# Reading the comparison steps of two one-hot loops from a PSUM bank in place of SBUF, in a four-layer graph network on one core

## The chip, the cores and the metric

The kernel runs on one core of a Trainium2 chip. The metric is the device time of one launch in microseconds. The engines are called by the names of the profile: PE (TensorE matmul), PEld (its weight load), DVE (VectorE), ACT (ScalarE), POOL (GpSimd), SP (SyncE, which here only issues DMAs).

## The reference, cut to what matters

Four graph layers run over the same 200,000 edges and 12,500 nodes with 32 features; before each one `x` is normalised and rectified.

```
edge_index = stack([src, dst])
h = relu(layernorm(x));  x = x + L0(h, src, dst)             # mean of h[src] over dst, concat, matmul, relu
h = relu(layernorm(x));  x = x + L1(h, edge_index)           # attention: softmax of q[dst].k[src] by dst
h = relu(layernorm(x));  x = x + L2(h, edge_index, edge_attr)# edge MLPs, summed by dst and by src, node MLP
h = relu(layernorm(x));  x = x + L3(h, edge_index)           # attention with softmax by src
```

Every layer needs edges in the order of a node id: sums by `dst` (layers 0, 1, 2) and by `src` (layers 2, 3). The kernel makes both orders itself by a counting sort: it counts how many edges each node has, and finds the position of every edge among those of its node.

## The kernel before, in words

The 200,704 edge slots (padded) are held as 128 partitions of `NC` = 1568 columns. A node id is split into its low seven bits (`low`, 128 values) and the rest (`high`, `NB` = 98 values). For a few columns at a time, DVE compares `low` with the numbers 0 to 127 and `high` with 0 to 97, and so writes two one-hot tiles, A and B, in bfloat16 (class `Hots`, method `make`, L156 to L160). PE multiplies A by B, column by column, and so accumulates the 128 x 98 table of counts. The numbers 0 to 127 that the ids are compared with, called steps here, stand in the SBUF tile `iox`, in bfloat16, each repeated eight times side by side, so that the compare reads them densely.

There are four users of `Hots`, and they are named by their tiles:

- `hist0`: the first histogram (of `dst`), 8 columns at a time, 196 times, at the start of the program.
- `rank0`: the ranking of `dst`, 4 columns at a time, 392 steps. In step t DVE makes A and B (L158, L159), a third one-hot `rank0O` of the edges of the step (L298, an int16 row compared with the partition's number), converts the last positions to integers (L302), multiplies what PE found by B (L305) and sums it (L308). PE and ACT hand a 128 x 98 running table to and fro, column by column, between (L358, L320).
- `hist1`: the second histogram (of `src`), 8 columns at a time, made in every second step of the `rank0` loop by the same engines.
- `rank1`: the ranking of `src`, in the same way as `rank0`, in the next stage.

**The rank0 stage.** As soon as a group of four columns has its positions, POOL issues four indirect DMAs (L572), each of which scatters 128 records of one column to their sorted place `rec` in DRAM. There are 1568 of them. The records wait in four slot buffers of 28 columns (7 steps each); DVE may start on the next 28 columns only when all the scatters that read the buffer four before have landed (the wait ahead of L592). SP brings the edge attributes into the slots and zeroes DRAM arrays beside it. The stage ends when the last scatter has landed.

**The rank1 stage.** POOL gathers, by 1568 indirect DMAs (L824), the source rows of layer 0 in the sorted order, in 28 pieces of 56 columns and three buffers. When a piece has landed DVE converts a mask into a PSUM bank (L847), runs 32 prefix-sum scans over the piece (L675), and then does 16 steps of `rank1` from the third piece on. The stage ends when the last piece is scanned and stored. Layers 1 to 3 follow, each with 1568 indirect DMAs on POOL as well (L965, L1239, L1247).

What sets the order is the program order on each engine and semaphores between engines; nothing else schedules the work. The PSUM bank array is called `banks` in the profile, `psum[0]` to `psum[7]` in the code. In the rank0 stage banks 0 to 6 are in use by the loops and bank 7 by one small matmul after them; in the rank1 stage bank 1 holds the mask in its first 56 columns.

Of the kernel before, what the change touches and what calls it, by code (L numbers as in the profile page):

```python
# [8 lines left out]
ALU = mybir.AluOpType  # L9
# [4 lines left out]
P = 128  # L14
NB = (N + P - 1) // P
# [10 lines left out]
GC = 4  # L26
HG = 8
# [13 lines left out]
def gnn_kernel(nc, x, src, dst, edge_attr, W0, b0, Wq, Wk, Wv, Wo, W1f, b1f, W2f, b2f, W1b, b1b, W2b, b2b,  # L41
               W1n, b1n, W2n, b2n, w3, fc_w, fc_b, bias3, out):
    ctx = ExitStack()
    with ctx:
# [43 lines left out]
        psum = [banks[:, i, :] for i in range(8)]  # L88

        def chained(eng, name):  # L90
            s, n = sem(name), [0]

            def link(ins):
                n[0] += 1
                ins.then_inc(s, 1)
                eng.wait_ge(s, n[0])
            return link
# [24 lines left out]
        iof = sb("iof", [P, P], F32)  # L122
        iox = sb("iox", [P, P, HG], BF16)
# [21 lines left out]
        peak = sb("peak", [P, HEADS], F32)  # L145
        tailb = sb("tailb", [P, D], F32)

        class Hots:


            def __init__(self, name, c, low, high, depth, columns):
                self.low, self.high, self.depth, self.columns = low, high, depth, columns
                self.A = [sb(f"{name}A{u}", [P, P, columns], BF16, c) for u in range(depth)]
                self.B = [sb(f"{name}B{u}", [P, NB, columns], BF16, c) for u in range(depth)]

            def make(self, dve, g):  # L156
                u, n, at = g % self.depth, self.columns, slice(g * self.columns, (g + 1) * self.columns)
                dve.tensor_tensor(self.A[u][:, :, :], self.low[:, at].unsqueeze(1).to_broadcast([P, P, n]), iox[:, :, 0:n], ALU.is_equal)  # L158
                return dve.tensor_tensor(self.B[u][:, :, :], self.high[:, at].unsqueeze(1).to_broadcast([P, NB, n]), iox[:, 0:NB, 0:n],  # L159
                                         ALU.is_equal)  # L160

            def count(self, pe, g, bank, first, last):
# [254 lines left out]
        with Scope() as c:  # L417
            idso = [sb(f"idso{k}", [P, NC], I32, c) for k in range(2)]
            low = [sb(f"low{k}", [P, NC], BF16, c) for k in range(2)]
            high = [sb(f"high{k}", [P, NC], BF16, c) for k in range(2)]  # L420
            hots0 = Hots("rank0", c, low[0], high[0], 4, GC)
            hots1 = Hots("hist1", c, low[1], high[1], 2, HG)
            with Scope() as c1:
                low32 = sb("low32", [P, NC], I32, c1)
                lowf = sb("lowf", [P, NC], F32, c1)
                turned0 = Lows("lows0", c1, 0, lowf, 5)
                hist0 = Hots("hist0", c1, low[0], high[0], 3, HG)
                high32 = sb("high32", [P, NC], I32, c1)
                ioi = sb("ioi", [P, P], I32, c1)
                iopi = sb("iopi", [P, 1], I32, c1)  # L430
# [101 lines left out]
            with nc.Block() as block:  # L532
                @block.sync
                def _(sp):
                    sp.wait_ge(s_zeros, 2)
                    for s in range(SL):
                        u = s % RECS
                        rank0.sp_row(sp, s)
                        if s >= RECS:
                            sp.wait_ge(s_put[u], s // RECS * (16 * SC))  # L540
                        at = slice(s * SC, (s + 1) * SC)
                        sp.dma_start(slots[u][0:EFULL, :, 2:RW], ea_v[:, at, :]).then_inc(s_attr[u], 16)
                        n = min(SC, max(EPART - s * SC, 0))
                        if n:
                            sp.dma_start(slots[u][EFULL:EFULL + 1, 0:n, 2:RW], ea_r[:, s * SC:s * SC + n, :]).then_inc(s_attr[u], 16)
                        for z in range(2 * s, 2 * s + 2):
                            sp.dma_start(spread[0:ER, :].rearrange("(p z c) w -> z p c w", z=ZP, c=14)[z], zeros[:, :, :]).then_inc(s_zeroed, 16)
                        if s == 12:
                            sp.wait_ge(norm0.s_done, 1)
                            sp.dma_start(by_node(table0), Hs[:, 0:NB, :]).then_inc(s_table0, 16)  # L550
                    for z in range(14):
                        sp.dma_start(spread3[0:ER, :].rearrange("(p z c) w -> z p (c w)", z=14, c=NC // 14)[z],
                                     zeros[:, :, :].rearrange("p c w -> p (c w)")[:, 0:NC // 14 * HEADS // 2 * 2]).then_inc(s_zeroed, 16)
                    sp.wait_ge(s_table0, 16)
                    sp.wait_ge(s_zeroed, (2 * SL + 14) * 16)

                def attr_total(s):
                    u, total = s % RECS, 0
                    for i in range(u, s + 1, RECS):
                        total += 32 if EPART > i * SC else 16  # L560
                    return total

                @block.gpsimd
                def _(pool):
                    for s in range(SL):
                        u = s % RECS
                        pool.wait_ge(s_attr[u], attr_total(s))
                        pool.wait_ge(s_named, s + 1)
                        for g in range(s * SG, (s + 1) * SG):
                            pool.wait_ge(rank0.pos, g + 1)  # L570
                            for j in range(g % SG * GC, (g % SG + 1) * GC):
                                pool.indirect_dma_start(rec, bass.IndirectOffsetOnAxis(ap=place[u][:, j:j + 1], axis=0),  # L572
                                                        slots[u][:, j, :], None).then_inc(s_put[u], 16)
                    for u in range(RECS):
                        pool.wait_ge(s_put[u], SL // RECS * (16 * SC))

                @block.vector
                def _(dve):
                    link = chained(dve, "chain_rank0")
                    dve.memset(zeros[:, :, :], 0.0).then_inc(s_zeros, 1)  # L580
                    for u in range(RECS):
                        ins = dve.memset(slots[u][:, :, :], 0)
                    ins.then_inc(s_zeros, 1)
                    dve.wait_ge(s_zeros, 2)
                    for t in range(GR + 4):
                        if t < GR and t % SG == 0:
                            s = t // SG
                            if s >= RECS:
                                dve.wait_ge(s_put[s % RECS], s // RECS * (16 * SC))
                            at = slice(s * SC, (s + 1) * SC)  # L590
                            for w, k in ((0, 1), (1, 0)):
                                ins = dve.tensor_copy(slots[s % RECS][:, :, w:w + 1], idso[k][:, at].unsqueeze(2))  # L592
                            ins.then_inc(s_named, 1)
                        rank0.dve_step(dve, t)
                        if t < GR and t % 2:
                            g = t // 2
                            if g >= 2:
                                dve.wait_ge(s_hist1, g - 1)
                            hots1.make(dve, g).then_inc(s_hot1, 1)
                        if t == 30:  # L600
                            norm0.dve_first(dve, link)
                        if t == 40:
                            norm0.dve_second(dve, link)
                    dve.wait_ge(s_hist1, HR)
                    node_tables(dve, s_counts1, s_sums1, link, 1, psum[1][:, 0:NB], psum[6][:, 0:NB], psum[7][:, 0:NB], c)

                @block.scalar
                def _(act):
                    for t in range(GR + 1):
                        rank0.act_step(act, t)  # L610
                        if t == 35:
                            norm0.act(act)

                @block.tensor
                def _(pe):
                    rank0.pe_seed(pe)
                    for t in range(GR + 1):
                        rank0.pe_step(pe, t)
                        if t < GR and t % 2:
                            g = t // 2  # L620
                            pe.wait_ge(s_hot1, g + 1)
                            hots1.count(pe, g, psum[1], g == 0, g == HR - 1).then_inc(s_hist1, 1)
                    table_sums(pe, s_counts1, s_sums1, 1, 6)
# [149 lines left out]
        with Scope() as c:  # L773
# [5 lines left out]
            low32 = sb("low32_b", [P, NC], I32, c)  # L779
            high32 = sb("high32_b", [P, NC], I32, c)  # L780
            lowf = sb("lowf_b", [P, NC], F32, c)
            hots = Hots("rank1", c, low, high, 4, GC)
            turned1 = Lows("lows1", c, 1, lowf, 6)
            order0 = Order("order0", c, 0)
            rank1 = Rank("rank1", c, 1, hots, lambda g: turn[:, g * GC:(g + 1) * GC])
# [10 lines left out]
            with nc.Block() as block:  # L796
# [32 lines left out]
                def _(dve):  # L829
# [9 lines left out]
                    dve.memset(keep[0][:, 0:1], 0.0)  # L839
                    link(dve.tensor_tensor(keep[0][:, 1:NC], near[0][:, 1:NC], near[0][:, 0:NC - 1], ALU.is_equal))  # L840
                    order0.dve_second(dve, link, psum[1])
                    for i in range(PC):
                        dve.wait_ge(s_got0[i % 3], (i // 3 + 1) * (16 * CW))
                        if i:
# [680 lines left out]
```

## Time and profile before

| | us |
|---|---|
| median of 3 runs | 14025.32 |
| lowest and highest | 14010.37, 14027.51 |
| profiled execution, device time | 14021.11 |
| its span | 14019.3 |
| POOL busy | 9829.8 (70%) |
| PE busy | 5475.0 (39%) |
| DVE busy | 5074.0 (36%) |
| ACT busy | 2297.9 (16%) |

Times in the trace count from the start of the span. The rank0 stage lies from about 347 to 2442 us, the rank1 stage from about 2455 to 4462 us. A timeline row gives the start, the duration, the engine, the line, the operation, what it writes and reads, and in brackets how long the engine sat idle before it and what released it. On DVE one instruction starts while the last is still counted, by some 0.08 us, so durations of neighbours overlap a little. The idle time of an engine is put down to a releaser; "issue" means that it waited for nothing that the profile shows.

### The profile page before, as it was taken

How to read it: one execution, taken by the hardware profiler on the slowest of the kernel's cores; microseconds unless marked ns; L12 is line 12 of the kernel's file. 1: busy time of each engine (PE TensorE's matmuls, PEld its weight loads, DVE VectorE, ACT ScalarE, POOL GpSimd, SP SyncE). 2: the span in 40 equal slices, each digit the busy share in tenths (PEclk: the TensorE clock that was granted, in tenths of full speed). 3: DMA queues.
4: the chain of work that ended last, by engine and by line, in shares of the span. 5: the costliest groups of instructions: out<-in, count | busy, mean ns of one | idle time of the engine just before them, and what ended most of it. 6: DMA issues, size and time to landing. Idle time of an engine off the chain costs nothing. (4 is left out here: it accounts for less than half of the span.)

```text
span 14019.3 us, 93708 instructions
## 1 busy us (share of the span) xinstructions
PE 5475.0 (39%) x26613; PEld 3895.1 (28%) x26940; DVE 5074.0 (36%) x16503; ACT 2297.9 (16%) x6585; POOL 9829.8 (70%) x10211
## 2 busy tenths in 40 slices
PE   8888885266663200000024655555455310000002
PEld 6776664144442100000012333333233200000002
DVE  7655453355553133333211010101010242655552
ACT  0433332144442000000011111111111000000000
POOL 0777777777777577777667777777777636777773
PEclk9555555677776555555555555555555555555555
DMA  0222221222221122222111111111111233222221
GB/s 12 60 58 50 53 50 46 82 56 56 58 56 36 31 55 55 55 55 55 31 34 33 27 33 27 33 27 33 27 33 24 73 103 32 68 71 72 72 72 49
DMA packets 902039, 685.58 MB, mean 49 GB/s; under 512 B 670168, under 2 KB 827992, under 8 KB 894360
## 3 DMA queue, kind: packets, MB, share of 16 engines
q1 hardware_dynamic: 571948, 487.82, 11.8%
q0 software_dynamic: 326560, 191.43, 8.3%
q8 instruction: 223, 3.65, 0.1%
q14 instruction: 288, 2.36, 0.1%
q10 hardware_dynamic: 3020, 0.32, 0.0%
HBM read 373.74 MB, written 305.14 MB: 48 GB/s over the span
## 5 line engine op out<-in xcount | busy, mean ns | idle before, releaser
L572 POOL DMA_INDIRECT rec<-slot,place x1568 | 1585.4, 1011 | 855.6 <-issue 460.2
L824 POOL DMA_INDIRECT got<-table,far x1568 | 1515.4, 966 | 494.8 <-issue 477.4
L965 POOL DMA_INDIRECT l1got<-table,far x1568 | 1496.4, 954 | 500.5 <-issue 500.5
L1247 POOL DMA_INDIRECT flow<-message,turn x1568 | 1503.7, 959 | 488.5 <-issue 477.6
L965 POOL DMA_INDIRECT l3got<-table,far x1568 | 1481.8, 945 | 499.8 <-issue 499.8
L1239 POOL DMA_INDIRECT comb<-table,far x1568 | 1481.7, 945 | 477.7 <-issue 477.7
L1055 PE MATMUL banks<-fix_diag,ones 128*128 128x512 f32 x4 | 4.1, 1141 | 4315.3 <-DVE fix_diag L1079 4315.3
L1055 PEld LDWEIGHTS banks<-fix_diag,ones 128*128 128x128 f32 x4 | 1.0, 311 | 4316.0 <-DVE fix_diag L1079 4316.0
L1318 PE MATMUL banks<-ident,comb 128*80 128x128 f32 x1568 | 393.1, 407 | 1917.4 <-DMA comb<-table,far 1917.4
L1272 DVE COPY message<-far 128x56 int32<-128x56 int32 x28 | 7.4, 263 | 3047.3 <-DMA flow<-message,turn 3047.3
L361 PE MATMUL banks<-rank0base,rank0Of 128*128 128x98 f32 x3136 | 1045.6, 440 | 0.0
L1318 PEld LDWEIGHTS banks<-ident,comb 128*80 128x80 f32 x1568 | 288.6, 202 | 1972.6 <-issue 1940.3
L361 PEld LDWEIGHTS banks<-rank0base,rank0Of 128*128 128x128 f32 x3136 | 818.6, 320 | 0.0
L1021 DVE TENSOR_TENSOR_SCAN l3out<-banks,tail,l3out 128x56 f32<-128x56 f32 x3564 | 804.9, 311 | 1.0
L361 PE MATMUL banks<-rank1base,rank1Of 128*128 128x98 f32 x3136 | 771.1, 335 | 0.0
L1333 PE MATMUL banks<-w,hid 128*128 128x64 f32 x3136 | 740.0, 414 | 0.0
L1333 PEld LDWEIGHTS banks<-w,hid 128*128 128x128 f32 x3136 | 668.1, 314 | 242.4 <-issue 242.4
L1324 PE MATMUL banks<-feat,wflow 80*128 80x512 f32 x784 | 722.7, 1023 | 0.0
L361 PEld LDWEIGHTS banks<-rank1base,rank1Of 128*128 128x128 f32 x3136 | 602.0, 238 | 0.0
L1289 ACT ACTIVATE feat<-banks 80x512 f32<-80x512 f32 x392 | 232.5, 593 | 2059.0 <-PE banks L1318 2057.5
L1123 DVE TENSOR_TENSOR l1near<-l1near,l1got 128x1792 f32<-128x1792 f32 x28 | 57.0, 2036 | 1287.0 <-DMA l1got<-table,far 1287.0
L358 PE MATMUL banks<-rank1B,rank1A 128*128 128x98 bf16 x1568 | 411.2, 262 | 188.0 <-ACT rank1base L320 160.8
(313 smaller groups left out, 13396.5 us busy)
## 6 DMA issues: line engine op xcount, KB each, us to landing
sums<-l3out SPq DMA_DIRECT2D x28, 3808.0 KB, 11.4
rank0row<-lows SPq DMA_DIRECT2D x56, 896.0 KB
rank1row<-lows SPq DMA_DIRECT2D x56, 896.0 KB
sums<-l1out SPq DMA_DIRECT2D x28, 1120.0 KB, 4.2
spread<-zeros SPq DMA_DIRECT2D x126, 224.0 KB
came<-flow SPq DMA_DIRECT2D x28, 952.0 KB, 6.7
rec<-slot,place POOLq DMA_INDIRECT x1568
got<-table,far POOLq DMA_INDIRECT x1568
```

Of the source, the lines that this page charges most:

```text
L358: pe.matmul(psum[0][:, 0:NB], A[:, :, j], B[:, :, j], start=False, stop=False, skip_group_check=True)\
L361: pe.matmul(R, self.Of[h % 2][:, j, :], self.base[n % 2][:, :], start=True, stop=False, skip_group_check=True)
L572: pool.indirect_dma_start(rec, bass.IndirectOffsetOnAxis(ap=place[u][:, j:j + 1], axis=0), slots[u][:, j, :], None).then_inc(s_put[u], 16)
L824: pool.indirect_dma_start(got[i % 3][:, j, :], None, table0, bass.IndirectOffsetOnAxis(ap=far[0][:, i * CW + j:i * CW + j + 1], axis=0))\
L965: pool.indirect_dma_start(self.gots[i % 2][:, j, :], None, self.table, bass.IndirectOffsetOnAxis(ap=far[self.k][:, i * CW + j:i * CW + j + ...
L1021: ins = dve.tensor_tensor_scan(out[:, :, f], self.fall[u][:, :, h], out[:, :, f], 0.0 if i == 0 else tail[:, f:f + 1], ALU.mult, ALU.add)
L1239: pool.indirect_dma_start(comb[i % 2][:, j, 0:D], None, table2, bass.IndirectOffsetOnAxis(ap=far[0][:, i * CW + j:i * CW + j + 1], axis=0))\
L1247: pool.indirect_dma_start(flow, bass.IndirectOffsetOnAxis(ap=turn[:, at:at + 1], axis=0), message[(i - 1) % 2][:, j, :], None).then_inc(s_ ...
L1289: act.activation(feat[t % 2][:, :], psum[t % 2][0:FW, :], ACT.Copy).then_inc(s_feat, 1)
L1318: ins = pe.transpose(psum[t % 2][0:FW, j * P:(j + 1) * P], comb[u][:, t % PG * GC + j, :], ident[:, :])
L1324: pe.matmul(psum[2 + h % 2][:, :], wflow[:, :], feat[h % 2][:, :], start=True, stop=True).then_inc(s_hidden, 1)
L1333: ins = pe.matmul(bank[:, j * 2 * D:(j + 1) * 2 * D], hid[o % 2][:, j * P:(j + 1) * P], w2[:, :], start=False, stop=True, skip_group_check ...
```

## The change

The compares of `rank0`, `hist1` and `rank1` read the steps from a 128 x 128 float32 region of PSUM (the last quarter of bank 7 in the rank0 stage, of bank 1 in the rank1 stage), each number spread over the 4 or 8 columns by a broadcast, in place of the bfloat16 tile `iox` in SBUF. `hist0` goes on reading `iox`. One copy of 128 x 128 numbers into the bank is added at the start of the rank0 stage, and one ahead of the loop of the rank1 stage. No other instruction is added, removed or moved.

```diff
+        steps_bank = [psum[7][:, 3 * P:4 * P], psum[1][:, 3 * P:4 * P]]
+
+        def sbuf_steps(n):
+            return iox[:, :, 0:n]
+
+        def bank_steps(k):
+            return lambda n: steps_bank[k].unsqueeze(2).to_broadcast([P, P, n])
+
         class Hots:
-            def __init__(self, name, c, low, high, depth, columns):
-                self.low, self.high, self.depth, self.columns = low, high, depth, columns
+            def __init__(self, name, c, low, high, depth, columns, steps):
+                self.low, self.high, self.depth, self.columns, self.steps = low, high, depth, columns, steps
...
-                dve.tensor_tensor(self.A[u][:, :, :], self.low[:, at].unsqueeze(1).to_broadcast([P, P, n]), iox[:, :, 0:n], ALU.is_equal)
-                return dve.tensor_tensor(self.B[u][:, :, :], self.high[:, at].unsqueeze(1).to_broadcast([P, NB, n]), iox[:, 0:NB, 0:n],
+                dve.tensor_tensor(self.A[u][:, :, :], self.low[:, at].unsqueeze(1).to_broadcast([P, P, n]), self.steps(n), ALU.is_equal)
+                return dve.tensor_tensor(self.B[u][:, :, :], self.high[:, at].unsqueeze(1).to_broadcast([P, NB, n]), self.steps(n)[:, 0:NB, :],
                                          ALU.is_equal)
...
-            hots0 = Hots("rank0", c, low[0], high[0], 4, GC)
-            hots1 = Hots("hist1", c, low[1], high[1], 2, HG)
+            hots0 = Hots("rank0", c, low[0], high[0], 4, GC, bank_steps(0))
+            hots1 = Hots("hist1", c, low[1], high[1], 2, HG, bank_steps(0))
...
-                hist0 = Hots("hist0", c1, low[0], high[0], 3, HG)
+                hist0 = Hots("hist0", c1, low[0], high[0], 3, HG, sbuf_steps)
...
                     link = chained(dve, "chain_rank0")
+                    link(dve.tensor_copy(steps_bank[0], iof[:, :]))
                     dve.memset(zeros[:, :, :], 0.0).then_inc(s_zeros, 1)
...
-            hots = Hots("rank1", c, low, high, 4, GC)
+            hots = Hots("rank1", c, low, high, 4, GC, bank_steps(1))
...
                     order0.dve_second(dve, link, psum[1])
+                    link(dve.tensor_copy(steps_bank[1], iof[:, :]))
                     for i in range(PC):
```

## Rows read from the trace of the kernel before

**Rows 1.** The page: busy time by engine, and POOL in 40 slices.
```profile
PE 5475.0 (39%) x26613; PEld 3895.1 (28%) x26940; DVE 5074.0 (36%) x16503; ACT 2297.9 (16%) x6585; POOL 9829.8 (70%) x10211
...
POOL 0777777777777577777667777777777636777773
```
**Rows 2.** Groups by form, POOL: busy us, mean ns | idle before, releasers.
```profile
L572 POOL DMA_INDIRECT rec<-slot,place x1568 | 1585.4, 1011 | 855.6 <-issue 460.2 <-DMA slot<-in_edge_attr_dram 378.0 <-DVE place L302 17.4
L824 POOL DMA_INDIRECT got<-table,far x1568 | 1515.4, 966 | 494.8 <-issue 477.4 <-DVE near L834 17.4
...
L965 POOL DMA_INDIRECT l3got<-table,far x1568 | 1481.8, 945 | 499.8 <-issue 499.8
```
**Rows 3.** Line L572: duration ns min/median/max, start of the first and last; who waited.
```profile
L572 POOL DMA_INDIRECT rec<-slot,place x1568: 954/959/4928, 379.1 to 2441.1; - x196
...
  DVE slot L592: 425.9, 39
```
**Rows 4.** Lines L824 and L965, in the same form.
```profile
L824 POOL DMA_INDIRECT got<-table,far x1568: 940/945/2739, 2459.5 to 4451.4; - x196
...
L965 POOL DMA_INDIRECT l3got<-table,far x1568: 938/945/1159, 11727.8 to 13708.2; - x196
```
**Rows 5.** Timeline, DVE and POOL in the rank0 stage: the first stretched scatters.
```profile
385.32 0.68 DVE L158 TENSOR_TENSOR hist1A<-low,iox 128x1024 bf16<-128x1024 bf16 x1
...
385.65 1.19 POOL L572 DMA_INDIRECT rec<-slot,place  x1 [0.31 <-issue]
...
387.01 0.35 DVE L298 TENSOR_SCALAR rank0O<-rank0row,iop 128x512 bf16<-128x512 int16 x1
...
387.14 1.07 POOL L572 DMA_INDIRECT rec<-slot,place  x1 [0.30 <-issue]
```
**Rows 6.** Timeline, the last stretched gather of the rank1 stage.
```profile
4408.73 0.36 DVE L159 TENSOR_TENSOR rank1B<-high_b,iox 128x392 bf16<-128x392 bf16 x1
...
4408.82 1.07 POOL L824 DMA_INDIRECT got<-table,far  x1 [0.30 <-issue]
```
**Rows 7.** Groups by form, DVE: the compares, and instructions that read a PSUM operand.
```profile
L305 DVE TENSOR_TENSOR rank0prod<-banks,rank0B 128x392 f32<-128x392 f32 x392 | 220.8, 563 | 463.3 <-PE banks L362 463.3
...
L1446 DVE TENSOR_TENSOR l3out<-l3got,banks 128x7168 f32<-128x7168 f32 x28 | 213.4, 7621 | 28.1 <-ACT l3out L979 28.1
...
L158 DVE TENSOR_TENSOR rank0A<-low,iox 128x512 bf16<-128x512 bf16 x392 | 164.3, 419 | 22.3 <-DMA rank0row<-lows 22.3
...
L159 DVE TENSOR_TENSOR rank0B<-high,iox 128x392 bf16<-128x392 bf16 x392 | 139.6, 356 | 0.0
...
L158 DVE TENSOR_TENSOR hist1A<-low,iox 128x1024 bf16<-128x1024 bf16 x196 | 133.5, 681 | 0.0
...
L159 DVE TENSOR_TENSOR hist1B<-high,iox 128x784 bf16<-128x784 bf16 x196 | 109.5, 559 | 0.0
...
L1012 DVE TENSOR_TENSOR l3arg<-l3arg,banks 128x224 f32<-128x224 f32 x28 | 10.8, 386 | 1.0
```
**Rows 8.** Waits in 600 to 900 us: total, times, longest.
```profile
DVE rank0prod L305 <- PE banks L362: 122.9, 65, 2.2
```
**Rows 9.** Timeline, DVE: starts of rounds of 28 columns in the rank0 stage.
```profile
643.12 0.41 DVE L592 COPY slot<-idso 128x28 int32<-128x28 int32 x2
...
869.57 0.27 DVE L592 COPY slot<-idso 128x28 int32<-128x28 int32 x2
...
907.87 0.28 DVE L592 COPY slot<-idso 128x28 int32<-128x28 int32 x2 [6.20 <-DMA rec<-slot,place]
```
**Rows 10.** Timeline, DVE in the rank1 stage: the start of pieces 7 and 24.
```profile
3029.87 0.22 DVE L847 CAST banks<-keep 128x56 f32<-128x56 bf16 x1 [12.09 <-DMA got<-table,far]
...
4240.20 0.22 DVE L847 CAST banks<-keep 128x56 f32<-128x56 bf16 x1 [10.80 <-DMA got<-table,far]
```
**Rows 11.** Windows within piece 7: length, busy by engine, granted clock, DMA.
```profile
3037.00:3059.00 22.00, 18.66 (x104) 15.19 (x107) 14.15 (x44) 9.55 (x30) 16.72 (x18) 0.50 0.31 97
3060.00:3089.00 29.00, 23.60 (x189) 16.18 (x191) 19.41 (x55) 17.50 (x55) 21.99 (x24) 1.00 0.18 45
```

## The prediction

> **What bounds the kernel now.** I read the page first: POOL is the busiest engine by far, 70% against 39% for PE and 36% for DVE, and its 40 slices are level from the second on [rows 1]. Then I took the two stages that the change touches, by POOL's groups. In the rank0 stage the 1568 scatters take 1011 ns each, and apart from one wait of 378.0 us before the first of them POOL idles only by "issue", 460.2 us, and 17.4 us under DVE's name, which is what the same gap of 0.3 us comes to where a new group begins [rows 2]. In the rank1 stage the gathers take 966 ns each, and 477.4 of 494.8 us of idle time are "issue" [rows 2]. So both stages last as long as POOL's string of indirect DMAs. The other engines wait for it: DVE waits 425.9 us for scatters to land [rows 3], and at every piece of the rank1 stage 10.8 us or more for the gathers [rows 10].
>
> The second thing to see is that POOL's DMAs are not equal. In rank0 the least is 954 and the median 959 ns, but the mean is 1011 [rows 2, 3]; in rank1 940, 945 and 966 [rows 2, 4]; in layer 3 least, median and mean are 938, 945 and 945 [rows 2, 4]. A tail of long ones costs 1568 x 57 ns = 89 us in rank0 and 1568 x 26 ns = 41 us in rank1, counted from the least. The timeline says what they wait for. The scatter at 385.65 took 1.19 us, 0.24 over the usual 0.95. Take that from its end with some 0.12 us for its own first part, and it was held to about 386.00, where hist1A, begun at 385.32, ends (385.32 + 0.68). The one at 387.14 is 0.12 too long and was held to 387.36, the end of rank0O (387.01 + 0.35) [rows 5]. The gather at 4408.82 is 0.13 too long, and rank1B ends at 4409.09 [rows 6]. I put every stretched row (over 0.03 us too long) to the DVE instruction that ended when it was released. From the first [rows 5] to the last [rows 6] they are: hist1A 69 rows with 24.4 us, hist1B 97 with 23.4, rank0A 69 with 9.4, rank0B 44 with 7.0, in all 64.2 us in rank0; rank1A 88 with 17.0 and rank1B 97 with 13.6, in all 30.6 us in rank1; rank0O 113 with 11.8 us and rank1O 21 with 1.7. The few others, some 10 us, lie on instructions that stay as they are. The constant first part came out as 0.11 to 0.13 us in each of these classes. That is a lock: POOL's DMA needs something about 0.12 us after its start that a DVE compare holds until it ends.
>
> **What the change does to POOL.** The compares get one operand from PSUM. DVE instructions of that form are in the trace. L1446 has one SBUF and one broadcast PSUM operand and takes 7621 ns, 28 times [rows 7], in layer 3, where POOL gathers all the while: its longest gather there is 1159 ns and its mean 945 [rows 2, 4]. A lock over 7.6 us would make rows several us long. In rank0 itself, 302 scatters had their point of 0.12 us inside L305 (one operand from PSUM) or L308, and none of those was stretched. So I take all 64.2 + 30.6 = 94.8 us as freed; the bounds are 0 and 94.8.
>
> What is left is O (L298), which isn't changed. In rank0 its 113 hits are what chance gives (392 x 0.35 us / 1.26 us between two of POOL's DMAs = 109); in rank1 it had only 21, because a gather that has just been held by A or B does not meet O right behind them. With A and B out of the way rank1O should come to what rank0O has, about 12 us: +10 us. The bounds are 0 (hits as now) and +25 us (each hit loses half of 0.35 us in both stages: 2 x 109 x 0.175 = 38, less the 13.5 of now).
>
> **What it costs DVE.** The nearest rows with a PSUM operand are L305, 392 elements in 563 ns, and L1012, 224 in 386 ns: 1.05 ns per element [rows 7]. The compares of now go from 559 ns for 784 to 681 for 1024 elements: 0.51 ns per element [rows 7]. By the first slope 512 elements take 689 ns, 784 take 976 and 1024 take 1228. So A goes from 419 to 689 (+270), B from 356 to 563 (+207), hist1A from 681 to 1228 (+547), hist1B from 559 to 976 (+417). A step gets +0.48 us, and in rank0, with half a hist1 in each, +0.96 us. Bounds: 0, if the rate stays as it is, and these. I take these: 374 us more for DVE in rank0 (392 x 0.96) and 187 in rank1.
>
> Is that covered? In rank0, while DVE is not held by the slots, a round of 7 steps takes (869.57 - 643.12) / 7 = 32.4 us, 4.6 us a step [rows 9], and DVE waits for PE 65 times with 122.9 us, 1.9 us in every step [rows 8]. So PE and ACT set that pace and 0.96 us fits in DVE's 1.9. POOL wants 28 x (1.011 + 0.294) = 36.5 us for the round now (0.294 = 460.2 / 1568) and about 35.0 without the stretching. The chain at 32.4 stays faster, so from 907.87 us on DVE goes on waiting for POOL as it does now [rows 9]. If the cover were gone, up to (35.0 - 32.4) / 7 = 0.37 us a step would still be free. In rank1 a piece has 16 steps, so +7.6 us at most, and DVE now waits 10.8 us or more for the next piece [rows 10], of which POOL's faster piece takes about 1.1. Most of the 0.48 us hides behind PE there too. One thing could eat the rest: in piece 7 PE's granted clock is 0.50 (its lower level, 1.2 GHz) for the first 22 us after the scans and 1.00 after that, PE having been busy [rows 11]. I count on no change of that.
>
> The two copies cost about 0.3 us each (128 elements at the slope above, with the same fixed part). The first is on the path to the first row load; the second is behind waits.
>
> **Sum.** 14021.1 - 64.2 - 30.6 + 10 + 0.3 = 13936.6 us for the profiled execution. It was 4.2 us below the median of the three runs; I forecast 13938, between 13936.6 and 13940.8.
>
> **A rule against it.** The stretched rows above end with `tensor_tensor` instructions, 464 of them. The Trainium skill, page "SBUF — State Buffer", section "Who interferes with whom", holds that a `tensor_tensor` with both inputs in SBUF takes only the read side of a port pair shared by DVE and POOL, and that it does not stall a DMA whose descriptors POOL makes, since those need the write side (it marks this as inferred). By that the 94.8 us would not come, and the sum would be 14021.4. This case's trace speaks against the inference: 464 stretched DMAs ending 0.12 us behind the compare. The same section says that an instruction with at most one SBUF input, outside the two-port modes, does not contend, which the 302 unstretched scatters bear out.
>
> **Rivals.**
>
> 1. *PSUM does not free POOL, and the longer compares hold it longer.* A lock of length w costs by w squared (chance of a hit times mean rest). Less the 0.08 us by which neighbours on DVE overlap, the four now hold 0.60, 0.48, 0.34 and 0.28 us, and 1.15, 0.90, 0.61 and 0.48 then: factors 3.7, 3.5, 3.2, 2.9. Rank0: 64.2 becomes 223, rank1: 30.6 becomes 94, together +222: 14243 us. It decides as soon as the first operand, still in SBUF, is enough for a lock; the 28 L1446 speak against it. Chance 4%.
>
> 2. *DVE's compares come onto the PE-ACT chain.* If all 0.96 us went into each step, a round would take 32.4 + 6.7 = 39.1 us, 56 rounds 2190 us from about 347 us on, and with POOL's last group of 5 us the stage would end near 2542 in place of 2442: +100, less the 20.6 won in rank1: 14100 us. It decides once more than 0.37 us a step is exposed. The 1.9 us of waiting per step speak against it. Chance 3%.
>
> 3. *Nothing happens to POOL*: a stretch is given back elsewhere, or is tied to something else at the ends of these instructions. Then the time is 14021 and DVE is just busier. The rule above would have this result. Chance 6%.
>
> 4. *Half of it*: O and the compares of the new length meet POOL in some other way, say hold it over the part that the unchanged rate would take. Then 40 to 60 us are won: about 13970. Chance 9%.
>
> **How the numbers follow.** My forecast has 78%. Its own range is 13915 to 13960: 94.8 freed with nothing new on O and the lower of the runs shown, to the full +25 on O and the runs' spread. Rival 4 extends the range to 13975; what is left out is rivals 1 to 3 and the edges. No change that can be measured here is taken as within 0.2%, 28 us. Faster: 78% + 9% = 87%. Same: rival 3, 6%. Slower: rivals 1 and 2, 7%.
>
> **What would show it.** Right: the mean of L572 falls to about 970 ns and of L824 to about 952, their least unchanged; stretched rows end with L298 alone; A and B take some 690 and 563 ns, hist1A and hist1B 1230 and 975; the waits of L305 for PE shrink by about what the compares grow; DVE still waits at L592 and L847. Wrong: stretched scatters that end with L158 or L159; POOL waiting for DVE's `place`; L847 no longer waiting, with POOL held up by the pieces.

## The result, and the profile after

The changed kernel takes 13923.38 us (median of 4 runs, 13918.33 to 13928.52), the kernel before 14024.65 us beside it: a ratio of 0.993, 95% interval 0.9913 to 0.9947. The forecast was 13938 us, in a range of 13915 to 13960 of its own, and to 13975 with rival 4. The profiled execution has a span of 13916.5 us in place of 14019.3.

The page of the changed kernel, as in [rows 1]:
```profile
PE 5456.7 (39%) x26940; PEld 3850.2 (28%) x26940; DVE 5602.5 (40%) x16505; ACT 2294.0 (16%) x6585; POOL 9729.6 (70%) x10211
...
POOL 0677777777776577777577777777777637777773
```
DVE is busy for 528 us more, POOL for 100 us less, and the span is 103 us shorter. That is the whole change in three numbers: the work that grew was covered, the engine that sets the end lost time.

POOL's groups of the changed kernel, which answer to [rows 2]:
```profile
L580 POOL DMA_INDIRECT rec<-slot,place x1568 | 1512.1, 964 | 856.9 <-issue 467.7 <-DMA slot<-in_edge_attr_dram 379.1 <-DVE place L310 10.1
...
L833 POOL DMA_INDIRECT got<-table,far x1568 | 1489.0, 950 | 495.0 <-issue 477.5 <-DVE near L843 17.4
...
L975 POOL DMA_INDIRECT l3got<-table,far x1568 | 1480.5, 944 | 500.1 <-issue 500.1
```
The scatters fell from 1011 to 964 ns in the mean and the gathers of the rank1 stage from 966 to 950, while the untouched gathers of layer 3 stayed at 944. POOL's idle time is what it was. The least and the median did not move, as line L580 shows beside [rows 3]; under it who waited for it:
```profile
L580 POOL DMA_INDIRECT rec<-slot,place x1568: 954/958/4789, 380.3 to 2369.3; - x196
...
  DVE slot L601: 264.3, 31
```
So what shrank is the tail of long DMAs: over the least, 1568 x 57 ns = 89 us of it in the scatters before, 1568 x 10 ns = 16 us now. DVE still waits for scatters, with 264.3 us in place of 425.9, since its rounds are as fast as before and POOL's are faster.

Where a DMA now meets a compare, in the timeline of the changed kernel (beside [rows 5]):
```profile
706.32 1.21 DVE L166 TENSOR_TENSOR hist1A<-low,banks 128x1024 bf16<-128x1024 bf16 x1
706.73 0.96 POOL L580 DMA_INDIRECT rec<-slot,place  x1 [0.30 <-issue]
707.44 0.96 DVE L167 TENSOR_TENSOR hist1B<-high,banks 128x784 bf16<-128x784 bf16 x1
707.99 0.96 POOL L580 DMA_INDIRECT rec<-slot,place  x1 [0.30 <-issue]
```
Both scatters start in the middle of a compare and take the usual 0.96 us. Over the whole trace no stretched row ends with L166 or L167 any more, where 464 did.

The compares themselves, in the changed kernel, beside [rows 7]:
```profile
L166 DVE TENSOR_TENSOR rank0A<-low,banks 128x512 bf16<-128x512 bf16 x392 | 266.3, 679 | 16.8 <-DMA rank0row<-lows 16.8
...
L166 DVE TENSOR_TENSOR hist1A<-low,banks 128x1024 bf16<-128x1024 bf16 x196 | 237.3, 1211 | 0.0
...
L167 DVE TENSOR_TENSOR rank0B<-high,banks 128x392 bf16<-128x392 bf16 x392 | 217.8, 556 | 0.0
...
L167 DVE TENSOR_TENSOR hist1B<-high,banks 128x784 bf16<-128x784 bf16 x196 | 189.1, 965 | 0.0
```
They came out at 679, 556, 1211 and 965 ns, 7 to 17 ns under the 689, 563, 1228 and 976 taken from the PSUM rows. And what hides them, DVE's wait for PE in 600 to 900 us, beside [rows 8]:
```profile
DVE rank0prod L313 <- PE banks L370: 62.6, 65, 1.4
```
It is 0.96 us a step in place of 1.9: the 0.93 us by which DVE's work in a step grew came out of its waiting ((122.9 - 62.6) / 65 = 0.93). In the rank1 stage the least wait for a piece is 9.60 us in place of 10.8 [rows 10]:
```profile
3584.03 0.22 DVE L857 CAST banks<-keep 128x56 f32<-128x56 bf16 x1 [9.60 <-DMA got<-table,far]
```

### The profile page after: what moved, and what is told of

It reads as the page before. It is cut to its first block and busy times, and to the rows that moved or that the text cites. A ratio compares the mean times of both kernels' runs of the same rounds, so it can differ in the third digit from the quotient of the medians.

```text
span 13916.5 us, 94037 instructions
## 1 busy us (share of the span) xinstructions
PE 5456.7 (39%) x26940; PEld 3850.2 (28%) x26940; DVE 5602.5 (40%) x16505; ACT 2294.0 (16%) x6585; POOL 9729.6 (70%) x10211
## 5 line engine op out<-in xcount | busy, mean ns | idle before, releaser
L580 POOL DMA_INDIRECT rec<-slot,place x1568 | 1512.1, 964 | 856.9 <-issue 467.7
L350 PE MATMUL banks<-earlier,identb 128*128 128x512 bf16 x784 | 420.8, 537 | 641.0 <-DVE rank1O L306 545.9
L1133 DVE TENSOR_TENSOR l1near<-l1near,l1got 128x1792 f32<-128x1792 f32 x28 | 56.8, 2028 | 1290.4 <-DMA l1got<-table,far 1290.4
```

Source lines behind the costliest of these rows:

```text
L350: pe.matmul(bank[:, :], identb[:, :], earlier[:, :, :].rearrange("p c e -> p (c e)"), start=True, stop=False, skip_group_check=True)
```

## The experiments

Two sets were run, each of four kernels on one chip. The kernel before took 14037.89 us (median) beside the first set and 14039.83 beside the second. In what follows "stretched" is counted as in the prediction, by matching each long POOL row of the timeline to the DVE row that ended when it was released.

**e1_sbuf_f32: the same slow compares, with both operands in SBUF.**
```diff
         def bank_steps(k):
-            return lambda n: steps_bank[k].unsqueeze(2).to_broadcast([P, P, n])
+            return lambda n: iof[:, :].unsqueeze(2).to_broadcast([P, P, n])
```


> The changed kernel, but the three loops compare with the float32 steps in SBUF (iof, spread over the columns by the same broadcast) in place of the float32 steps in PSUM; the copies into the bank stay. So DVE has the same rate as in the changed kernel (A about 680, B 556, hist1A 1210, hist1B 965 ns), but two operands in SBUF. Theory (a compare with both operands in SBUF holds POOL's next DMA until it ends): the longer compares hold it longer, cost growing with the square of their length, so the stretched DMAs that end with them come to about 220 us in rank0 and 94 us in rank1 in place of 64 and 31 of the kernel before: 14150 to 14260 us. Rival (POOL gains because the compares are slower and fall differently in time, wherever the steps stand): as the changed kernel, 13923 us.

Measured: 14165.83 us, ratio 1.0088 (1.0071 to 1.0104), slower than the kernel before. Its POOL groups, and two of its compares:
```profile
L580 POOL DMA_INDIRECT rec<-slot,place x1568 | 1701.7, 1085 | 856.1 <-issue 453.7 <-DMA slot<-in_edge_attr_dram 378.6 <-DVE place L310 23.8
...
L833 POOL DMA_INDIRECT got<-table,far x1568 | 1537.5, 981 | 494.8 <-issue 477.4 <-DVE near L843 17.4
...
L166 DVE TENSOR_TENSOR rank0A<-low,iof 128x512 bf16<-128x512 bf16 x392 | 267.6, 683 | 18.6 <-DMA rank0row<-lows 18.6
...
L166 DVE TENSOR_TENSOR hist1A<-low,iof 128x1024 bf16<-128x1024 bf16 x196 | 238.1, 1215 | 0.0
```
And the longest scatter held by a compare, in its timeline:
```profile
1347.11 1.22 DVE L166 TENSOR_TENSOR hist1A<-low,iof 128x1024 bf16<-128x1024 bf16 x1
1347.15 2.01 POOL L580 DMA_INDIRECT rec<-slot,place  x1 [0.30 <-issue]
```
The compares are as long as in the changed kernel (683 and 1215 ns against 679 and 1211), and where the scatter at 706.73 went through in 0.96 us, this one was held for 1.06, to the end of the compare. The two kernels differ only in the memory of that operand. So neither the rate nor the place in time of the compares frees POOL; the memory of the second operand does. The rival is out. In size the theory was too high: the stretches by compares came to 193 us in rank0 and 50 in rank1, where 220 and 94 were expected. hist1A holds 183 scatters and hist1B behind it only 3: a DMA held to the end of one compare is past its point by the time the next runs, which the rule by squares, taken for each compare alone, does not know.

**e3_hist1_only and e7_ranks_only: the two halves of the change.**
```diff
# e3_hist1_only
-            hots0 = Hots("rank0", c, low[0], high[0], 4, GC, bank_steps(0))
+            hots0 = Hots("rank0", c, low[0], high[0], 4, GC, sbuf_steps)
...
-            hots = Hots("rank1", c, low, high, 4, GC, bank_steps(1))
+            hots = Hots("rank1", c, low, high, 4, GC, sbuf_steps)
# e7_ranks_only
-            hots1 = Hots("hist1", c, low[1], high[1], 2, HG, bank_steps(0))
+            hots1 = Hots("hist1", c, low[1], high[1], 2, HG, sbuf_steps)
```


> Only hist1 reads its steps from PSUM; rank0 and rank1 read the bfloat16 tile in SBUF as in the kernel before. Theory: the 47.8 us that hist1A and hist1B cost POOL go, the 16 us of rank0A and rank0B and the 31 us of rank1A and rank1B stay within some 20 us, since the DMAs then meet DVE at other moments: 13960 to 13995 us, no stretched scatter ending with hist1A or hist1B. Rival (a DMA freed of one compare is caught by the next, so a part of the change brings little): 14000 us or more, with the stretched scatters that end with rank0A and rank0B at 40 us or more.

> Only rank0 and rank1 read their steps from PSUM; hist1 compares with the bfloat16 tile in SBUF as before: the other half of e3_hist1_only. Theory (each compare costs POOL by itself): the 16 us of rank0A and rank0B and the 31 us of rank1A and rank1B go, the 48 us of hist1A and hist1B stay within 20: 40 to 65 us faster than the kernel before, and rank1's gathers as in the changed kernel (mean 950 ns). Rival (the histogram's compares catch what the ranking's no longer hold): stretched scatters that end with hist1A or hist1B cost 70 us or more, 25 us faster or less.

Measured: e3 13986.51 us, ratio 0.9961 (0.9947 to 0.9975); e7 13975.70 us, ratio 0.9954 (0.9940 to 0.9967). POOL's groups of e3:
```profile
L580 POOL DMA_INDIRECT rec<-slot,place x1568 | 1529.5, 975 | 856.3 <-issue 467.1 <-DMA slot<-in_edge_attr_dram 378.6 <-DVE place L310 10.4
L833 POOL DMA_INDIRECT got<-table,far x1568 | 1525.9, 973 | 494.8 <-issue 477.5 <-DVE near L843 17.3
```
and of e7:
```profile
L580 POOL DMA_INDIRECT rec<-slot,place x1568 | 1559.9, 995 | 856.2 <-issue 468.0 <-DMA slot<-in_edge_attr_dram 378.4 <-DVE place L310 9.8
...
L833 POOL DMA_INDIRECT got<-table,far x1568 | 1488.7, 949 | 495.0 <-issue 477.6 <-DVE near L843 17.3
```
In e3 no stretched row ends with a hist1 compare, rank0A and rank0B still cost 14.6 us and rank1A and rank1B 43.7. In e7 hist1A and hist1B cost 45.2 us, and the gathers of rank1 take 949 ns as in the changed kernel. Against the kernel before beside them e3 is 51 us faster and e7 64 (40 to 65 expected). The halves multiply to 0.9961 x 0.9954 = 0.9915, which is the whole (0.993 at first, 0.9917 when repeated below, inside each other's intervals). Both theories held, and both rivals are out: each half frees what its own compares held. The sizes are not fixed, though: rank1A and rank1B, the same instructions as in the kernel before, cost 43.7 us in e3 in place of 30.6.

**e4_extra1 and e4_extra3: how much cover is left.** One or three more compares per step of rank0, of the form of rank0A, written to a tile that nobody reads.
```diff
+                for x in self.extra:
+                    dve.tensor_tensor(x[u][:, :, :], self.low[:, at].unsqueeze(1).to_broadcast([P, P, n]), self.steps(n), ALU.is_equal)
                 dve.tensor_tensor(self.A[u][:, :, :], ...
```


> The changed kernel with one more compare of the form of rank0A in every step of rank0, written to a tile that nobody reads: some 0.60 us more of DVE per step. Theory (PE and ACT set the pace of a step and DVE has 62.6 us / 65 = 0.96 us of waiting left in it): DVE's wait for PE falls to about 0.36 us a step, the round of 28 columns stays under POOL's 35.5 us, time 13923 us within 10. Rival (DVE is on the chain by now): a round goes from 32.6 to 36.8 us, 56 x 1.3 us over POOL's, 13996 us.

> The changed kernel with three more such compares per step of rank0, some 1.80 us more of DVE. Theory: DVE is busy 4.66 - 0.96 = 3.70 us a step, so with 1.80 more it sets the pace at 5.5 us, 38.5 us a round, and the stage ends near 347 + 56 x 38.5 + 5 = 2508 in place of 2370: about 14060 us, with DVE no longer waiting for scatters and POOL waiting for positions. Rival (DVE runs so far ahead that its time does not count): 13923 us.

Measured: with one 13937.26 us, ratio 0.9927 (0.9907 to 0.9947), as the changed kernel; with three 14038.46 us, ratio 1.0003 (0.9992 to 1.0013), so the whole gain is gone. Neither time is the one expected: the first lies 14 us over 13923, where within 10 was expected, and the second 22 us under 14060. The kernel before was 13 us slower beside them than beside the first measurement, so the ratios are the better comparison. With one, POOL's group, and the wait in 600 to 900 us:
```profile
L583 POOL DMA_INDIRECT rec<-slot,place x1568 | 1510.9, 964 | 857.2 <-issue 471.4 <-DMA slot<-in_edge_attr_dram 379.5 <-DVE place L313 6.1
...
DVE rank0prod L316 <- PE banks L373: 25.3, 53, 0.8
```
With three, the same group, and the product that was L305 in the kernel before, with its wait over the whole stage:
```profile
L583 POOL DMA_INDIRECT rec<-slot,place x1568 | 1505.5, 960 | 969.0 <-issue 445.5 <-DMA slot<-in_edge_attr_dram 378.9 <-DVE place L313 144.7
...
L316 DVE TENSOR_TENSOR rank0prod<-banks,rank0B 128x392 f32<-128x392 f32 x392 | 217.2, 554 | 2.5 <-PE banks L373 2.5
```
With one more, DVE's wait falls from 62.6 to 25.3 us in that window, by 0.57 us a step, and POOL notices nothing. With three DVE waits for PE only 2.5 us in 392 steps, POOL waits 144.7 us for positions, and its string ends at 2475.7 in place of 2370.2 (2508 was expected: a step came to 5.4 us, not 5.5). So rival 2 of the prediction is real, and it begins between 0.6 and 1.8 us a step beyond what the change added.

**e8_after_again, e5_O_psum and e6_more_psum: the other instructions that hold POOL.** e8 is the changed kernel repeated. In e5 the third one-hot reads a PSUM operand too, one column that is copied into the bank at the start of each of the two stages. In e6 the scans of the two attention layers also write to banks 4 to 7, so that the product L1133 (L1123 before) reads one operand there; their masks move to free ends of banks 2 and 3.
```diff
# e5_O_psum
-                    dve.tensor_scalar(self.O[t % 4][...], self.row[s % 2][:, at:at + GC * P], iop[:, 0:1], None, ALU.is_equal)
+                    dve.tensor_tensor(self.O[t % 4][...], self.row[s % 2][:, at:at + GC * P],
+                                      mine_bank[self.k].to_broadcast([P, GC * P]), ALU.is_equal)
# e6_more_psum, besides
-                        ins = dve.tensor_tensor_scan(nr[:, :, f], mask, nr[:, :, f], ...)
+                        ins = dve.tensor_tensor_scan(self.ahead[:, :, f], mask, nr[:, :, f], ...)
...
-                link(dve.tensor_tensor(nr[:, :, :], nr[:, :, :], got[:, :, 0:D], ALU.mult))
+                link(dve.tensor_tensor(nr[:, :, :], ahead, got[:, :, 0:D], ALU.mult))
```


> The changed kernel once more, on the chip and beside the runs of the three that follow: ratio to the kernel before 0.993, some 100 us faster.

> The changed kernel, with the third one-hot (rank0O, rank1O) made by a tensor_tensor of the int16 row in SBUF and the partition's number in PSUM, in place of a tensor_scalar. Theory (what holds POOL is also an instruction with one operand that takes SBUF's second port in a fast form; with a PSUM operand it can't): no stretched DMA ends with it any more, 1.4 us in rank0 and 6.8 us in rank1 less than in the changed kernel; the instruction takes some 680 ns in place of 361, +0.32 us of DVE a step, which is hidden as the 0.60 us of e4_extra1 were: 4 to 12 us faster than the changed kernel beside it. Rival (POOL is held by any reading of the row): the stretches grow with the length of the instruction, to 15 us or more, and the time stays or rises by 5 to 20 us.

> e5_O_psum, and in the two attention layers the scans over the gathered start rows write to four PSUM banks in place of SBUF, so that the product with the gathered rows (l1near, 28 instructions of 2028 ns with two SBUF operands) reads one operand from PSUM. Theory: the stretched gathers of layer 1 that end with this product (27 rows, 15.9 us in the changed kernel's trace) go, and the 4 us of l1arg stay: 15 to 27 us faster than the changed kernel. Rival (layer 1 does not end with POOL's string): only e5's part comes, 4 to 12 us.

Measured: e8 13915.26 us, ratio 0.9917 (0.9903 to 0.9930); e5 13922.45 us, ratio 0.9912 (0.9899 to 0.9926); e6 13893.31 us, ratio 0.9894 (0.9879 to 0.9909). So the gain of the changed kernel is 101 us at first and 125 us when repeated, where some 100 was expected; POOL's two strings are as long in e8's profile as in the first, within 0.6 us, and where the 24 us between the two gains come from is open, since the kernel before left no trace on that chip. Of e5, POOL's gathers in rank1, the new instruction, and a group of layer 2 that is not touched:
```profile
L835 POOL DMA_INDIRECT got<-table,far x1568 | 1483.5, 946 | 495.0 <-issue 477.5 <-DVE near L845 17.5
...
L307 DVE TENSOR_TENSOR rank0O<-rank0row,banks 128x512 bf16<-128x512 int16 x392 | 267.4, 682 | 0.0
...
L1260 POOL DMA_INDIRECT flow<-message,turn x1568 | 1502.7, 958 | 500.5 <-issue 478.1 <-ACT message L1317 22.4
```
No stretched row ends with the third one-hot any more, and POOL's two strings are 7.8 us shorter than in e8 (1988.6 and 1961.0 us against 1990.5 and 1966.9), as expected, and the rival, by which the stretches would grow, is out. But the time did not show it: median and profile of e5 are no better than e8's. In its profile POOL waits 22.4 us for ACT in layer 2 (10.8 us in the changed kernel's first profile, nothing in e8's), of which 11.6 in one place, behind 45 us in which PE's granted clock is 0.50 (7150 to 7195 us); in e8 it is 0.96 from 7145 to 7190 us. So the theory held for the DMAs, and for the time e5 is inconclusive. Of e6, layer 1's gathers and the product:
```profile
L979 POOL DMA_INDIRECT l1got<-table,far x1568 | 1479.9, 944 | 499.7 <-issue 499.7
...
L1137 DVE TENSOR_TENSOR l1near<-banks,l1got 128x1792 f32<-128x1792 f32 x28 | 56.7, 2025 | 1269.8 <-DMA l1got<-table,far 1269.8
```
The product takes 2025 ns as before, and the gathers fell from 957 (e8) to 944 ns, their string from 1999.4 to 1979.3 us. e6 is 22 us faster than e8, inside the 15 to 27 expected, and the fastest version here; the intervals of e6 and e8 overlap, so the 22 us rest on the traces as much as on the times. One part came out otherwise: the 4 us that end with l1arg were to stay, and 0.6 are left (27 rows in e8, 13 in e6), though that instruction was not edited; why was not tried.

## Why the prediction was right, point by point

- *POOL's string sets the end of both stages.* Right. From the start of the first DMA to the end of the last, it fell from 2062.9 to 1989.9 us in rank0 and from 1992.9 to 1966.6 in rank1, 99.3 us together, and the span by 102.8. The sum had 94.8 - 10 - 0.3 = 84.5.
- *All 94.8 us are freed.* Right, and shown: no compare is left among the ends of stretched rows, e1 brings them back with the operand in SBUF, e3 and e7 bring back one half each. Rivals 1 and 3 are out by that, and rival 4 by the size (99.3 us, not 40 to 60). The inference in the Trainium skill, page "SBUF — State Buffer", section "Who interferes with whom", that a `tensor_tensor` with both inputs in SBUF does not stall such a DMA, does not hold for these DMAs: the 464 rows went with the operand.
- *The DMAs end 0.12 us behind the compare.* Misread, in the part on the rule; nothing in the sum hangs on it. By [rows 5] the 0.12 us lie between the DMA's own start and its sensitive point. It ends some 0.84 us behind the compare (385.65 + 1.19 = 386.84, against 386.00).
- *O costs 10 us more.* Wrong, and the one term that was mis-sized. Rank0O fell from 113 hits with 11.8 us to 18 with 1.35, rank1O rose from 21 with 1.7 to 67 with 6.8: 5.4 us less in all, not 10 more. The step that failed is the one that took the hits for chance (392 x 0.35 / 1.26): that 113 was near 109 proved nothing. In the timeline the same 392 instructions, as long as before, lie over the sensitive point of a scatter 126 times in the kernel before and 54 times in the changed one. What sets this (DVE is released by POOL's landings, POOL goes on at its own steady beat, so the two run in step) is read from the program and was not tried. The 15.4 us too many here are the difference between the 84.5 us of the sum and the 99.3 that the strings lost; that the times differ by 15 us as well (13938 and 13923) is in part luck, as the last point below shows.
- *DVE's +0.48 and +0.96 us a step.* Right in size: 0.46 and 0.93 measured (679 - 419 + 556 - 356 = 460 ns, and half of 1211 - 681 + 965 - 559 = 936 besides).
- *The 0.96 us fit in DVE's wait for PE.* Right; the wait fell by 0.93 us a step, and e4_extra3 shows where it ends. Rival 2 did not come.
- *The clock in rank1 is unchanged.* Right: over the stage it is 0.75 before (2535 to 4452 us) and 0.76 after (2463 to 4354 us). From the fourth piece to the one before the last DVE waits 11.8 us in the mean in place of 12.9, and a piece takes 70.2 us in place of 71.2: the wait lost what POOL's faster piece takes, and the compares nothing beyond that.
- *What was not in the sum.* The rest of the program, which the change does not touch, moved too: single stages by between 11 us less and 6 us more, in all 3.5 us less (102.8 against 99.3). The clearest is the matmul stage after rank1. Its window in the kernel before:
```profile
4597.40:4706.50 109.10, 75.17 (x260) 50.56 (x260) 46.52 (x77) 15.94 (x41) 0.00 (x0) 0.60 0.00 1
```
in the changed kernel:
```profile
4499.10:4597.10 98.00, 64.00 (x260) 42.09 (x260) 46.57 (x77) 15.93 (x41) 0.04 (x1) 0.68 0.00 1
```
and in the changed kernel repeated (e8):
```profile
4499.70:4609.50 109.80, 75.86 (x260) 50.74 (x260) 46.57 (x77) 15.95 (x41) 0.02 (x1) 0.60 0.00 1
```
(columns: length, busy time of PE, PEld, DVE, ACT, POOL, then granted clock, DMA share, GB/s). The same 260 matmuls take 98 us at a mean granted clock of 0.68 and 109 to 110 at 0.60. It happened in one of the two profiles of the same program, so it is not the change's. In that profile the clock is 0.90 and 0.78 from 4509 to 4529 us and 0.50 on either side; the other two have 0.50 in that part throughout. Why was not tried.

## What to carry to other kernels

Where GpSimd's indirect DMAs set the time, look at the spread of their durations before their mean: a tail over a hard floor, whose rows end a fixed time after some DVE instruction, names that instruction. Moving one operand of it to PSUM bought back the tail here, even at half the rate on DVE, because DVE's own wait per step was larger than what its work grew by; read that wait first, since beyond it the gain is lost again (all of it with three extra compares a step). Count what holds the DMAs from the trace, and don't forecast by chance what two engines that release each other will do.

## What the runs showed of the hardware that was not expected

The hold goes both ways. In e1 the third one-hot, which was not edited, takes 530 ns in the median, where it takes 348 in the changed kernel with a few of up to 580:
```profile
L306 DVE TENSOR_SCALAR rank0O<-rank0row,iop x392: 341/530/541, 355.5 to 2438.5; 128x512 bf16<-128x512 int16 x196
```
There it is DVE that is held, by some 0.2 us: 358 of the 392 take over 0.42 us, each of them ends 0.09 us after the scatter under way, and each of these scatters had been held by rank0A of the same step. The others meet no scatter at that place. What decides is when the instruction starts, as two rows of the changed kernel show, the first 0.48 and the second 0.46 us after the start of its scatter:
```profile
2037.15 0.96 POOL L580 DMA_INDIRECT rec<-slot,place  x1 [0.30 <-issue]
2037.63 0.58 DVE L306 TENSOR_SCALAR rank0O<-rank0row,iop 128x512 bf16<-128x512 int16 x1
...
2110.47 0.96 POOL L580 DMA_INDIRECT rec<-slot,place  x1 [0.31 <-issue]
2110.93 0.35 DVE L306 TENSOR_SCALAR rank0O<-rank0row,iop 128x512 bf16<-128x512 int16 x1
```
All that start 0.47 to 0.62 us after the start of a scatter (without its stretch) are held, 358 in e1 and 28 in the changed kernel, and the eleven of the changed kernel that start 0.40 to 0.46 us after it take their usual 0.35 us. So the scatter does not keep DVE out over its whole 0.95 us. Its own sensitive point stays where the prediction found it, 0.11 to 0.13 us after its start, also in e1, where the compares last nearly twice as long.
